# A top-one expert layer of an eight-sublayer network as one planned block in two token halves

## The edit

Stage B becomes one block, ordered by the same scheduler, in two halves of 32 token tiles. The route of a half takes place alone, and its experts get their own 40 tiles (32 and 8 to spare, since each expert's rows are rounded up to whole tiles); tokens over the capacity are computed too, with weight zero. The bias of the gate and of the up matrix is folded into the weights (the first normalised column is a constant one, and row 0 of the weights is taken off the others), so ScalarE applies the relu straight from PSUM; hidden tiles and turned tiles go one by one instead of in pairs. The setup of stage C is made in the block of stage B, and the loads of stage D (its matrices and its first tiles of weights) are issued in the block of stage C. Loads that broadcast one row to partitions 1 to 127 are two loads (1 to 15, 16 to 127), in the stages G and H too.

```diff
+class GcnSetup:
...
+        dve.wait_ge(self.loaded, 144)
+        link(dve.tensor_reduce(fmax, fusion, AX.X, ALU.max))
+        dve.tensor_scalar(fusion, fusion, fmax, None, ALU.subtract).then_inc(self.shifted, 1)
+        yield
+        dve.wait_ge(self.exp_done, 1)
+        link(dve.tensor_reduce(fsum, fusion, AX.X, ALU.add))
+        link(dve.reciprocal(finv, fsum))
+        link(dve.tensor_tensor(fusion, fusion, self.slot_group[:, :], ALU.mult))
+        link(dve.tensor_reduce(slot_w, fusion, AX.X, ALU.add))
+        link(dve.tensor_tensor(slot_w, slot_w, finv, ALU.mult))
+        yield
+        link(dve.tensor_reduce(deg, self.adj[:, :, :], AX.X, ALU.add))
+        yield
+        link(dve.tensor_scalar(deg, deg, 1.0, None, ALU.add))
+        link(dve.tensor_scalar(zero, deg, 0.0, None, ALU.is_equal))
+        dve.tensor_tensor(deg, deg, zero, ALU.add).then_inc(self.deg_ready, 1)
+        link(dve.tensor_scalar(zero, zero, -1.0, 1.0, ALU.mult, ALU.add))
+        yield
+        dve.wait_ge(self.sqrt_done, 1)
+        link(dve.reciprocal(dinv, deg))
+        link(dve.tensor_tensor(dinv, dinv, zero, ALU.mult))
...
-            act.wait_ge(chain_sem, 2)
-            nc.scalar.activation(fusion[:, :], fusion[:, :], ACT.Exp).then_inc(exp_done, 1)
-            act.wait_ge(chain_sem, 12)
-            nc.scalar.activation(deg[:, :], deg[:, :], ACT.Sqrt).then_inc(sqrt_done, 1)
...
-            dve.wait_ge(loaded, 144)
-
-            link(dve.tensor_reduce(fmax[:, :], fusion[:, :], AX.X, ALU.max))
...
@@ group_gcns
+            next_weights.load(sp)
...
+            for t in range(D_WAYS):
+                next_weights.load_tile(sp, t)
...
-            if combine_next is not None:
-                combine_next(pool)
+            next_weights.combine(pool)
...
+    def load_tile(self, sp, t):
+        if t == 0:
+            sp.wait_ge(self.loaded, self.LOADS)
+            sp.wait_ge(self.bias_stored, 16)
+            for u in range(2):
+                sp.wait_ge(self.stored[u], 16 * LAYERS * W_CUTS // 2)
+        e = sp.value_load(self.route[:, t:t + 1], min_val=0, max_val=ROUTES - 1)
+        sp.dma_start(self.wt[t % D_WAYS][:, :], self.of_route[bass.ds(e, 1), :, :].rearrange("o p f -> (o p) f")
+                     ).then_inc(self.tile_in[t % D_WAYS], 16)
...
+REST = (slice(1, 16), slice(16, P))
...
+def half_tiles(h, top_k=2):
+
+    return top_k * HALVES[h][1] + SPARE
+
+
+def first_tile(h, top_k=2):
+
+    return sum(half_tiles(i, top_k) for i in range(h))
+
+
+def all_tiles(top_k=2):
+    return first_tile(len(HALVES), top_k)
...
-    "B": Experts("B", "L0_ffn", 1, 512, L0_CAPACITY, "relu", E * L0_CAPACITY // P),
+    "B": Experts("B", "L0_ffn", 1, 512, L0_CAPACITY, "relu", all_tiles(1)),
...
-def run_experts(nc, m, g_in, TILE_E, rows, result, ident, psum, weights, loaded, loads):
...
-def experts_layer(nc, m, g_in, X, STATS, MEAN, R, ident, psum, banks, rows, result, filled, fills, out, also):
-    layer_norm(nc, "ln" + m.name, STATS, MEAN, R, twice=(m.act == "gelu"))
-    with ExitStack() as stack:
-        sc = Scope(nc, stack, m.name)
-        XN = sc.sb("XN", [P, T, D])
-        LOG = sc.sb("logits", [P, T, E])
-        META = sc.sb("meta", [P, T, m.top_k, 2])
-        ROWS = sc.sb("rows", [P, T, m.top_k], U32)
-        TILE_E = sc.sb("tile_e", [1, 2, TURNS], I32)
-        expert_logits(nc, m, g_in, X, XN, MEAN, R, LOG, ident, banks, also)
-        route(nc, m, g_in, LOG, META, ROWS, TILE_E, banks)
-        weights = expert_weights(sc, m, g_in)
-        dispatch(nc, m, XN, META, ROWS, rows, filled, fills, weights[2])
-        run_experts(nc, m, g_in, TILE_E, rows, result, ident, psum, *weights)
-    combine(nc, m, X, STATS, result, out)
...
-        loads.append((flat[1:P, :], bcast(g_in[m.src + "_up_0"], [P - 1, E * H])))
+        for rows in REST:
+            loads.append((flat[rows, :], bcast(g_in[m.src + "_up_0"], [rows.stop - rows.start, E * H])))
...
+class FoldedBias:
...
+        for q in range(self.PARTS + 1):
+            if q == 0:
+                dve.wait_ge(self.logits.loaded, self.logits.loads)
+                w, row = self.logits.gate[:, :], self.logits.gate_b[:, :]
+            else:
+                dve.wait_ge(self.loaded, self.n_loads)
+                w, row = self.part(self.w_up, q - 1), self.part(self.first_row, q - 1)
+            link(dve.tensor_tensor(w, w, row, ALU.subtract))
+            dve.tensor_copy(w[0:1, :], row[0:1, :]).then_inc(self.ready, 1)
...
+class TopOneRoute:
+
+
+    STEPS, CHOSEN = 18, 3
...
...
+        link(dve.tensor_reduce(top, LOG, AX.X, ALU.max))
+        link(dve.tensor_tensor(equal, LOG, wide(top), ALU.is_equal))
+        yield
+        link(dve.tensor_tensor(equal, equal, rank, ALU.mult))
+        link(dve.tensor_reduce(best, equal, AX.X, ALU.max))
+        yield
+        link(dve.tensor_tensor(chosen, rank, wide(best), ALU.is_equal))
...
+        dve.wait_ge(self.counted, h + 1)
+        pU, pO = self.bank[:, 0:n * E], self.bank[:, n * E:2 * n * E]
+        link(dve.tensor_copy(tot, pO.rearrange("p (t e) -> p e t", e=E)))
+        yield
+        for e in range(E):
+            last = dve.tensor_tensor_scan(cum[:, e, :], b.ones[:, 0:n], tot[:, e, :], 0.0, ALU.mult, ALU.add)
...
+        dve.tensor_scalar(self.ROWS[:, t0:t0 + n, 0], row, float(ROW), None, ALU.mult).then_inc(self.routed, 1)
...
+class ReluRun(ExpertRun):
...
+        def turn(t):
+            pair = t // 2
+            pe.wait_ge(self.x_in[pair % self.SLOTS], 16 * (pair // self.SLOTS + 1))
+            if t >= 1:
+                pe.wait_ge(self.xT_ready, t)
+            nc.tensor.transpose(self.pX[:, 0:P], self.xt[pair % self.SLOTS][:, t % 2, X0:X0 + D],
+                                self.ident[:, :]).then_inc(self.turned, 1)
+
+        def up(t):
+            if t == 0:
+                self.fold.all_folded(pe)
+            e = experts.of(t, 0)
+            if t >= 2:
+                pe.wait_ge(self.act_ready, t - 1)
+            nc.tensor.matmul(self.pUp[t % 2][:, 0:m.hidden], self.xT[t % 2],
+                             self.w_up[:, bass.ds(e, 1), :].rearrange("p o f -> p (o f)"),
+                             start=True, stop=True)._wait_ge(self.xT_ready, t + 1).then_inc(self.up_done, 1)
+
+        def turn_h(t):
+            pe.wait_ge(self.act_ready, t + 1)
+            if t >= 1:
+                pe.wait_ge(self.hT_ready, t)
+            for c, (f0, nf) in enumerate(m.chunks):
+                last = nc.tensor.transpose(self.pH[:, c * P:(c + 1) * P], self.act_h[t % 2][:, f0:f0 + nf], self.ident[:, :])
+            last.then_inc(self.h_turned, 1)
+
+        def down(t):
+            e = experts.of(t, 1)
+            if t % 2 == 0 and t >= 2:
+                pe.wait_ge(self.down_read, t // 2)
+            for c in range(C):
+                last = nc.tensor.matmul(self.pY[:, (t % 2) * D:(t % 2 + 1) * D], self.hT[t % 2][:, c, :],
+                                        self.w_down[:, bass.ds(e, 1), c, :].rearrange("p o d -> p (o d)"),
+                                        start=(c == 0), stop=(c == C - 1))
+                if c == 0:
+                    last._wait_ge(self.hT_ready, t + 1)
+            last.then_inc(self.down_done, 1)
+
+        return phases(None, turn, None, up, None, turn_h, None, down)
...
+        def relu(t):
+            act.wait_ge(self.up_done, t + 1)
+            if t >= 2:
+                act.wait_ge(self.h_turned, t - 1)
+            nc.scalar.activation(self.act_h[t % 2][:, :], self.pUp[t % 2][:, 0:m.hidden], ACT.Relu).then_inc(self.act_ready, 1)
...
+        return phases(None, None, turn, None, relu, None, turn_h)
...
+        return {8: read, 10: tails, 11: finish}
...
+def plan_of_first_experts():
+
+    plan = Plan()
+    f = 2.35
+    half = [n for _, n in HALVES]
+    plan.add(("foldB", 0, None), "DVE", 0.3, at=3.0)
+    for q in range(1, FoldedBias.STEPS):
+        plan.add(("foldB", q, None), "DVE", 1.4, [("foldB", q - 1, None)], rank=20.0 + q, at=52.0)
+    for h in range(len(HALVES)):
+        start = 40.0 * h
+        pieces = range(first_group(h) // PIECE_GROUPS, (groups_of(h)[-1] + 1) // PIECE_GROUPS)
+        for i, q in enumerate(pieces):
+            plan_norm(plan, f"nB{q}", q, start + 3 * i, (f"nB{q - 1}", PieceNorm.STEPS - 1, None))
+        plan_logits(plan, "B", h, lambda g: start + 5 + 2.2 * (g - first_group(h)),
+                    lambda g: [(f"nB{g // PIECE_GROUPS}", PieceNorm.STEPS - 1, None), ("foldB", 0, None)]
+                    + ([last_step("rB0", TopOneRoute.STEPS)] if h else []))
+        plan_top_one_route(plan, h, start + 22)
+    first = 80.0
+    middle, end = first + f * half_tiles(0, 1), first + f * all_tiles(1)
+    plan_dispatch(plan, "B", 0, 30.0, 1.28, (), TopOneRoute, 1)
+    plan_dispatch(plan, "B", 1, first, (middle - 6 - first) / half[1], [("dB0", 0, half[0] - 1)], TopOneRoute, 1)
+    plan.chain("setupC", "DVE", [0.4, 1.0, 4.5, 0.7, 0.4], [last_step("rB1", TopOneRoute.STEPS)], 80.0)
```

(157 more changed lines are left out.)

888 lines of the change are left out of this document (273 added, 615 removed).

## What the kernel has to compute

```python
x = x + L0_gnn(layernorm(x), adj)             # stage A, attention on graphs
x = x + L0_ffn(layernorm(x))                  # stage B, below
x = x + L1_gnn(layernorm(x), adj)             # stage C, 5 node groups, two graph convolutions each
x = x + L1_ffn(layernorm(x))                  # stage D, one of 16 matrices for each token tile
x = x + L2_gnn(layernorm(x), adj); x = x + L2_ffn(layernorm(x))      # E, F
x = x + L3_gnn(layernorm(x), adj); x = x + L3_ffn(layernorm(x))      # G, H

def L0_ffn(h):                                # E = 8 experts, C = 1280 places for each, hidden size 512
    probs = softmax(h @ gate_w + gate_b)
    idx = argmax(probs); prb = probs[idx]
    pos = (cumsum(one_hot(idx)) * one_hot(idx)).sum(-1) - 1
    kept = pos < C
    buf = zeros(E, C, D).at[idx, where(kept, pos, C)].set(h, mode="drop")
    y = relu(buf @ w1 + b1) @ w2 + b2
    return nan_to_num(y[idx, min(pos, C - 1)] * prb * kept)
```

## The kernel as it stood

| | before |
|---|---|
| time, median of 3 | 2141.3 us |
| the profiled execution's own time | 2153.12 us |
| its span in the profile | 2151.3 us |
| mean granted TensorE clock | 0.851 |
| TensorE busy | 1627.5 us (76%) |
| VectorE busy | 1236.5 us (57%) |
| ScalarE busy | 928.3 us (43%) |
| POOL busy | 992.3 us (46%) |
| scatter of tokens, stage B (L1290) | x64, 62.3 us busy, 974 ns each |
| scatter of results, stage B (L1556) | x80, 78.5 us busy, 981 ns each |

### One profiled run, no edit

How to read it: one execution, slowest core, us unless ns; L and a number is a source line. 1 busy time by engine, 2 the same in 40 slices (tenths; PEclk the granted TensorE clock), 3 DMA queues, 4 the chain that set the end, 5 groups by cost and what they waited for, 6 DMA issues and landing times. The chain is left out here.

```text
span 2151.3 us, 39689 instructions
## 1 busy us (share of the span) xinstructions
PE 1627.5 (76%) x10754; PEld 1315.3 (61%) x10754; DVE 1236.5 (57%) x3922; ACT 928.3 (43%) x2416; POOL 992.3 (46%) x999
## 2 busy tenths in 40 slices
PE   3999975029992589699977565999689986874782
PEld 1777764017771479599954353777567665753672
DVE  5999965118996576645558865322862227721443
ACT  1444432213330434244458553666656545621341
POOL 3999930744441550011100176776127761377663
PEclk9999975559996689899998666999889977975897
DMA  9970030511112561066652012222312232121634
GB/s 211 282 175 2 2 69 5 173 34 42 54 49 81 153 220 25 16 188 189 190 150 72 9 53 70 77 82 80 94 36 82 75 106 62 54 78 56 193 94 139
DMA packets 214613, 205.80 MB, mean 96 GB/s; under 512 B 47488, under 2 KB 179037, under 8 KB 213001
## 3 DMA queue, kind: packets, MB, share of 16 engines
q1 hardware_dynamic: 188729, 145.10, 25.6%
q0 software_dynamic: 25680, 58.17, 8.1%
HBM read 121.10 MB, written 87.02 MB: 97 GB/s over the span
## 5 line engine op out<-in xcount | busy, mean ns | idle before, releaser
L2716 POOL DMA_INDIRECT dram_H_result<-Z_y,Z_place x144 | 143.0, 993 | 141.8 <-DVE Z_y L2702 106.1
L2571 POOL DMA_INDIRECT dram_F_result<-Z_y,Z_place x144 | 142.5, 990 | 140.0 <-ACT Z_y L2541 107.2
L2333 POOL DMA_INDIRECT dram_F_rows<-Z_XM,Z_F_rows x128 | 124.3, 971 | 160.2 <-DVE Z_F_rows L2292 119.7
L2556 DVE TENSOR_TENSOR Z_act_h<-Z_h,psum 128x341 f32<-128x341 f32 x144 | 73.6, 511 | 174.7 <-PE psum L2484 159.0
L801 POOL TENSOR_TENSOR all_X<-all_X,all_L_ffn_bo 128x128 f32<-128x128 f32 x64 | 29.1, 455 | 258.5 <-DVE D_lnb L120 258.5
L2333 POOL DMA_INDIRECT dram_H_rows<-Z_XM,Z_H_rows x128 | 122.9, 960 | 40.7 <-issue 38.0
L116 DVE BATCH_NORM_STATS2 all_STATS<-all_X 128x6 f32<-128x128 f32 x512 | 121.0, 284 | 34.9 <-DMA all_X<-in_x 7.7
L1556 POOL DMA_INDIRECT dram_B_result<-B_y,B_place x80 | 78.5, 981 | 129.4 <-DVE B_y L1543 90.2
L2695 DVE TENSOR_TENSOR Z_h<-psum,Hw_b_down 128x128 f32<-128x128 f32 x144 | 40.3, 291 | 161.3 <-PE psum L2646 72.6
L2504 PEld LDWEIGHTS psum<-Fw_w_down,Z_hT 128*128 128x128 f32 (+1 forms) x864 | 112.1, 196 | 32.8 <-issue 12.0
L2504 PE MATMUL psum<-Fw_w_down,Z_hT 128*128 (+1 forms) x864 | 125.9, 283 | 7.2 <-ACT Z_y L2541 5.2
(11 more groups left out here) (424 smaller groups left out, 4762.7 us busy)
## 6 DMA issues: line engine op xcount, KB each, us to landing
D_wt<-dram_D_weights SPq DMA_DIRECT2D x64, 514.0 KB, 3.5
dram_F_rows<-all_blank SPq DMA_DIRECT2D x1, 9504.0 KB, 55.6
dram_H_rows<-all_blank SPq DMA_DIRECT2D x1, 9504.0 KB, 77.4
Z_xt<-dram_F_rows SPq DMA_DIRECT2D x72, 132.0 KB, 2.3
Z_xt<-dram_H_rows SPq DMA_DIRECT2D x72, 132.0 KB, 2.4
D_w<-in_L_ffn_Wr POOLq DMA_DIRECT2D x8, 1024.0 KB, 6.2
dram_D_weights<-D_w POOLq DMA_DIRECT2D x8, 1024.0 KB, 5.0
Z_part<-dram_F_result SPq DMA_DIRECT2D x32, 256.0 KB, 3.0
```

Source lines behind the costliest of these rows:

```text
L2333: pool.indirect_dma_start(self.rows.rearrange("n c -> (n c)").unsqueeze(1), bass.IndirectOffsetOnAxis(ap=self.ROWS[:, t, k:k + 1], axis=0) ...
L2571: pool.indirect_dma_start(self.result, bass.IndirectOffsetOnAxis(ap=self.place[v][:, t % 2:t % 2 + 1], axis=0), self.y[u][:, t % 2, :], No ...
L2716: pool.indirect_dma_start(self.result, bass.IndirectOffsetOnAxis(ap=self.place[v][:, i:i + 1], axis=0), self.y[u][:, i, :], None, bounds_c ...
```

## A guess before measuring

No engine was taken to bound the changed part throughout: stretches follow one another, with TensorE bounding only the experts. Gains of 82 + 23 + 3 = 108 us, taken as 106, gave 2035 us, range 2010 to 2064.

## Timing with the edit

The edit saved 4.8% of the run time.

| | before | after |
|---|---|---|
| time, median | 2141.36 us (2132.53 to 2144.39) | 2036.06 us (2033.6 to 2038.93) |
| ratio | | 0.9515, 95% interval 0.9484 to 0.9546 |
| the profiled execution's own time | 2153.12 us | 2035.26 us |
| its span | 2151.3 us | 2033.4 us |
| mean granted TensorE clock | 0.851 | 0.881 |

The change makes the kernel 105 us faster by the medians.

A forecast was written before the change was run, and what follows sets the result against it.

The forecast's parts named there:

- The setup of stage C: Behind the experts, before stage C's first matmul: the setup moves off this stretch, 8 us of the 23 us there.
- the scatter of the tokens: Ahead of the first expert matmul: 32 scatters instead of 64, so 91.3 us become about 47.
- The experts' own time: Expert tiles, 469.29 to 666.41: still 80 tiles, TensorE-bound, so 197 us (2.46 us a tile) stays.
- the way to a slower kernel: Experts: one-bank hand-overs stall 80 tiles by 1.4 us, or VectorE's order delays; 112 us back, about 2147 us; slower 0.02.
- POOL kept up: Scatters beside the experts: 144 need at most 205 us of POOL from 340 on, ending before the experts do.
- Logits and routing of the first half: Stage A's last statistic to first scatter: 80.5 us become 42, half of it and a little fixed cost.
- The end of stage B: Last result scatter to stage C's first matmul, 51.8 us before: 23 us less from adds, setup and block end.
- The end of the separate block: After the last result scatter, before the first result is added: the block's end shrinks by 3 us.
- The adds moved under the experts: After the last result scatter: half of the 24 us of adds and statistics moves under the run, 12 us.
- The early loads of stage D: The routed layer's loads, issued early, give 3 us.
- Loads to 127 partitions cut in two: Two-piece loads counted as nothing, as their 127-partition loads stand off the path.
- the forecast's sum of terms: Whole kernel: 82 + 23 + 3 = 108 us gained, taken as 106 for some waits in the new order.

## Looking back

### Why the prediction was right, and where it was not

The forecast was 2035 us (2010 to 2064), and the kernel takes 2036.06. The direction and the main mechanism hold, and the sum comes out. That it comes out within 1 us is luck in part: several terms were off and cancelled, one gain was not forecast, and one condition was not seen.

**The main cause.** The kernel is faster because half of the preparation of stage B (the expert layer) no longer stands ahead of its experts: from stage A's last statistic to the first expert matmul it takes 95.6 us instead of 171.8. The largest part is the scatter of the tokens, 47.1 us for the first 32 tiles up to the first matmul where 64 took 91.3. With the first load made to wait for both halves, 40.4 us came back at once and the kernel took 2074.9 us. The forecast had 47 us for this stretch. The other 31.9 us are an earlier first scatter. No run separates what halving the logits and the routing gives there from what their new code and the absence of block ends give: the routing took 31.6 us for 64 tiles and takes 12.7 for 32, a little less than half.

**The experts' own time.** It was said to stay, as TensorE is busy throughout. It did: 196.5 us after 197.1, although VectorE's work there fell from 45.65 of 50 us to between 35.41 and 41.65 and ScalarE's rose from 15.77 to 28.05. Among the experts the tiles taken singly through one transposition bank cost nothing, so the way to a slower kernel (1.4 us of stall a tile) did not open, and POOL kept up.

**Logits and routing of the first half.** The 80.5 us from stage A's last statistic to the first scatter were to shrink to 42, "half of it and a little fixed cost"; they shrank to 48.6. This step failed. Halving the tiles does not halve the logits here, since the changed kernel turns the tiles of stage B through one bank of PSUM (the memory that TensorE writes its results to), where the one before alternated between two: a group of four tiles takes 3.50 us instead of 2.45. With a second bank put in, the group took 2.46 us and the first scatter came 7.0 us earlier. That is the whole miss of 6.6 us.

**The end of stage B.** Forecast were 23 us less between the last result scatter and stage C's first matmul; 26.7 were measured. The terms were mis-sized in both directions. The end of the separate block was put at 3 us, and the stretch from the last result scatter to the first add shrank by 8.8 (13.7 to 4.9). The adds moved under the experts were put at 12 us; the stretch of adds shrank by 10.4, and with all adds placed behind the experts only 6.0 us came back, since the first of them then fill the wait for the last results. The setup of stage C was put at 8 us; with it put back at the head of stage C the first matmul came 8.1 us later, but the next product, with the adjacency, only 3.4 us later. Most of this gain went into a new wait of 5.54 us for the adjacency's load, which the forecast did not see: it took the first matmul of stage C as the end of the stretch, and the wait lay behind it.

**The early loads of stage D.** They were put at 3 us, and from stage D's normalisation to its first product with its input weights it takes 5.1 us instead of 8.1. No run takes these loads back alone.

**Not forecast.** Stage C gained 7.0 us between its first adjacency product and its end. In the kernel before, and in the changed one with its setup put back, the granted clock is 0.66 in a stretch of 15 us in the middle of the stage; in the changed kernel it is 1.00 there, and the same holds for the four other profiled kernels that have the setup in stage B. With the setup put back 3.0 us of the 7.0 returned. That the clock is the cause of both is read from the rows and not shown by an experiment.

**Loads to 127 partitions cut in two.** The forecast counted this part of the change as nothing, because such loads stand off the path. This was wrong as a reading of the change, though it left the sum right. The forecast took the rows of the kernel before, where such a load of 1 MB ran in the last stages with nobody waiting for it. The change itself brings one of 2 MB into stage B, because the bias folded into the weights needs it. With these loads in one piece the kernel took 2091.5 us: VectorE stood 51.52 us at the folding of the up weights, and 50.9 of the 98.8 us gained up to stage C's first adjacency product were gone. The cut gives nothing over the kernel before; it avoids a cost that the rest of the change would have brought.

**The size of the whole.** Up to stage E the two profiled executions differ by 108 us, which is the forecast's sum of terms (82 in front of the experts, 23 behind them, 3 in stage D). In front only 76.2 were measured, and the new wait took 4.7 of the 26.7 behind; the 7.0 us of stage C, which nobody forecast, made up for it. So the agreement of the two sums is luck. The medians differ by 105.3 us. The remaining 9.8 us between the two profiled executions lie in stages E to H. Their mean granted clock was 0.83 before and 0.85 after, and it was 0.84 in the profiles of three changed kernels in which they took 1045.2 us.

### What to carry to other kernels

Cut a stage in two where one engine stands idle for all of a scatter, and price the cut by the time per item of the engine that scatters, since this was the part that came out as worked out (47 us forecast, 47.1 measured). Fixed costs and chains through one buffer do not halve: look at what the new code does per item before dividing the old rows by two. When work moves off the path, follow the next one or two waits as well, and look at every load that the new code adds, its partition count above all.

### What the runs showed of the hardware that was not expected

- In stretches in which a load to 127 partitions was on its way, 25 to 28 GB/s moved, with a DMA share of 0.06 to 0.07; with that load cut into 15 and 112 partitions, the weights of stage B moved at 213 GB/s in the same ten microseconds.
- The same instructions of stages E to H took between 1037.9 and 1047.7 us, with a mean granted clock between 0.85 and 0.83. This is more than several of the steps tested here are worth, so a step of some 5 us could be read from marks in the profile and hardly from the median. What decides between the levels stays open. Busy time of these stages in the changed kernel and in the one with two banks:

```profile
995.50:2033.40 1037.90, 773.18 (x4366) 604.50 (x4366) 512.11 (x1845) 535.41 (x1290) 537.40 (x546) 0.85 0.28 83
```

```profile
984.00:2029.20 1045.20, 780.60 (x4366) 612.29 (x4366) 511.52 (x1845) 535.37 (x1290) 536.04 (x546) 0.84 0.29 82
```

- The matmul counts are the same, and TensorE's busy time is 7.4 us longer in the second, which is about the difference of 7.3 us in length.
